# Image rounds of a convolution and attention kernel: five rolled loops written out as straight code

### Which function is being tuned?

```python
x = x + L0(groupnorm(x))      # 16 groups of 2 channels
x = x + L1(groupnorm(x))

def L0(x):                    # wq, wk, wv: 3x3 convolutions, wb: 7x7
    q, k, v, bias = conv(x, wq), conv(x, wk), conv(x, wv), conv(x, wb)
    attn = einsum('bchw,bcjw->bchj', q, k) / 16 + bias
    return einsum('bchw,bcjw->bchj', v, softmax(attn, axis=1))

def L1(x):                    # Fourier layer, 16 x 16 low modes at either end
    x_ft = rfft2(x)
    out_ft = zeros; out_ft[low rows] = mix(x_ft, weights1); out_ft[high rows] = mix(x_ft, weights2)
    return irfft2(out_ft)
```

### What was edited?

All five rolled loops over the images (SyncE, GpSimd, ScalarE, VectorE, TensorE) become Python loops at build time, so every round is emitted as its own instructions, with constant counts and addresses. The rolled loops behind the rounds stay.

```diff
-            with sp.Fori(2, B - 1) as b:
+            for b in range(2, B - 1):
                 iteration(b, True, True, True)
...
-            with pool.Fori(2, B) as b:
+            for b in range(2, B):
                 iteration(b, True, True)
...
-            with act.Fori(1, B - 1) as b:
+            for b in range(1, B - 1):
                 iteration(b, True, True)
...
-            with dve.Fori(1, B - 1) as b:
+            for b in range(1, B - 1):
                 iteration(b, True, True)
...
-            with pe.Fori(1, B - 1) as b:
+            for b in range(1, B - 1):
                 iteration(b, True, True)
```

### What does the profiler show before the change?

One profiled execution on the slowest core, in us unless ns is written; L12 is line 12 of the kernel. 1 busy time (PEld: TensorE's weight loads), 2 busy tenths in 40 slices (PEclk: granted clock), 3 DMA queues, 4 the chain that ended last, 5 costly groups with the idle time before them and its releaser, 6 DMA issues.

```text
span 2539.2 us, 107165 instructions
## 1 busy us (share of the span) xinstructions
PE 2238.7 (88%) x47760; PEld 2128.7 (84%) x47760; DVE 1723.5 (68%) x2958; ACT 957.0 (38%) x1409; POOL 107.3 (4%) x139
## 2 busy tenths in 40 slices
PE   1998999999999999998999999989999999677875
PEld 1998989898999999898989899989999999666442
DVE  5567686867776767777686868677767674655543
ACT  1443344343443434343443444434434343202441
POOL 0000100000000000000000000000000000200000
PEclk9999999999999999999999999999999999878988
DMA  2657475655556464747374656655664656285999
GB/s 79 251 188 263 166 239 200 224 221 198 216 209 240 170 249 167 263 158 277 145 274 176 231 201 224 225 200 216 211 239 172 247 180 226 76 222 108 311 332 327
DMA packets 279485, 540.86 MB, mean 213 GB/s; under 512 B 67424, under 2 KB 199200, under 8 KB 274080
## 3 DMA queue, kind: packets, MB, share of 16 engines
q1 hardware_dynamic: 279072, 534.21, 61.1%
HBM read 118.90 MB, written 69.21 MB: 74 GB/s over the span
## 4 chain that ended last, share of the span: by engine, by line
PE 72%; SPq 8%; DVE 7%; DMA 6%; issue 5%; ACT 1%; POOL 0%; DVEq 0%; POOLq 0%
PE ps L1248 34%; PE ps L1214 19%; PE ps L1263 5%; PE ps L1287 5%; PE ps L1276 3%; DVE st L774 3%; SPq L320 3%; PE ps L1298 2%; DMA xr<-in_x 2%; SPq L446 2%; PE ps L1408 2%; DMA out<-qkvb 1%; PE ps L1384 1%; SPq L287 1%; SPq L426 1%
## 5 line engine op out<-in xcount | busy, mean ns | idle before, releaser
L1214 PE MATMUL ps<-wqg_h,dd 128*128 128x96 f16 x4096 | 565.8, 210 | 82.5 <-issue 49.8
L1248 PE MATMUL ps<-wbo_s,dd 128*128 128x96 f16 (+2 forms) x5120 | 582.3, 198 | 28.7 <-issue 28.7
L1248 PE MATMUL ps<-wbo_l,dd 128*128 128x96 f16 (+2 forms) x5120 | 582.1, 198 | 12.1 <-issue 12.1
L1248 PE MATMUL ps<-wbo_h,dd 128*128 128x96 f16 (+2 forms) x5120 | 583.0, 199 | 2.6 <-issue 2.6
L1214 PE MATMUL ps<-wqg_s,dd 128*128 128x96 f16 x4096 | 565.9, 210 | 0.0
L1214 PE MATMUL ps<-wqg_l,dd 128*128 128x96 f16 x4096 | 565.8, 210 | 0.0
L1248 PEld LDWEIGHTS ps<-wbo_s,dd 128*128 128x128 f16 x5120 | 476.0, 98 | 43.5 <-issue 43.4
L1214 PEld LDWEIGHTS ps<-wqg_h,dd 128*128 128x128 f16 x4096 | 414.0, 101 | 86.1 <-issue 83.1
L1248 PEld LDWEIGHTS ps<-wbo_h,dd 128*128 128x128 f16 x5120 | 480.1, 98 | 0.1
L1248 PEld LDWEIGHTS ps<-wbo_l,dd 128*128 128x128 f16 x5120 | 473.8, 98 | 5.0 <-issue 5.0
L1248 PE MATMUL ps<-wbe_l,dd 128*128 128x64 f16 (+1 forms) x5120 | 438.1, 186 | 9.6 <-issue 9.4
(11 more groups left out here) (141 smaller groups left out, 3556.1 us busy)
## 6 DMA issues: line engine op xcount, KB each, us to landing
dd<-src SPq DMA_DIRECT2D x512, 660.0 KB, 4.6
x_scratch<-sc SPq DMA_DIRECT2D x60, 512.0 KB, 6.0
xin<-in_x SPq DMA_DIRECT2D x32, 608.0 KB, 7.4
xin<-in_x SPq DMA_DIRECT2D x32, 560.0 KB, 7.0
xr<-in_x SPq DMA_DIRECT2D x128, 128.0 KB, 5.6
dt<-in_x SPq DMA_DIRECT2D x128, 128.0 KB, 2.7
src<-x_scratch SPq DMA_DIRECT2D x4, 2048.0 KB, 11.5
v<-x_scratch SPq DMA_DIRECT2D x4, 2048.0 KB, 13.1
```

Of the source, the lines that this page charges most:

```text
L1214: last = mm(ps[:, 2 * k + j, i * T3:(i + 1) * T3], dd[:, at + t:at + t + W], wqg[part][:, ph, :], start=(ph == 1 and i + part == 0), stop= ...
L1248: last = mm(dst, dd[:, at + t:at + t + W], mov, start=start, stop=True, skip_group_check=True)
```

### How long did it take before?

| | before |
|---|---|
| median of 3 runs | 2542.43 us |
| profiled execution | 2541.44 us, span 2539.2 us |
| mean granted clock | 0.958 |
| PE busy | 2238.7 us (88%), 47760 matmuls |
| VectorE busy | 1723.5 us (68%) |
| ScalarE busy | 957.0 us (38%) |
| chain that ended last | PE 72%, SP's queue 8%, VectorE 7%, DMA 6%, issue 5% |
| instruction fetch by DMA | 399 + 14 packets, 6.54 + 0.11 MB |

### What was predicted before the run?

The matmul stream on PE was taken to bound the sixteen image rounds. Removing 14 edges of 4.8 us, 67 us, gives 2475 us; 5 us charged for mid-round issue stops makes 2480 us, range 2464 to 2502.

### What happened to the run time?

Faster: a run takes 2.7% less time than it did.

With all five loops written out the kernel takes 2474.73 us (median of 4 runs, 2464.11 to 2487.38) against 2543.86 us before (median of 4, 2542.18 to 2546.25): a ratio of 0.9734, 95% interval 0.9709 to 0.9759. The profiled execution took 2476.0 us, span 2474.2, which is 65.0 us less than the span before. The runs after lie further apart than those before.

What follows compares the result with a forecast made beforehand.

Steps and rivals of the forecast that it cites:

- The jump's stop and the half clock as the terms of the sum: At each TensorE loop edge: 3.0 us of standstill goes, plus 1.8 us on average from the 48 slow matmuls behind it.
- Fourteen edges: PE's issue waits ahead of line 1214, read as 14 stops of 3 us: 13 jumps back and the exit.
- The 5 us charged for straight code running dry in mid-round: Inside written-out rounds: more issue stops like the 2.48 us one seen in the last round give back 5 us.
- A new wait on the fill of the next image: At some edges PE, arriving 3 us earlier, may meet a dd fill (5.47 us between rounds 0 and 1); nothing charged.
- The way to slower: Straight code fetched worse than a loop: 14 rounds each gain three 2.5 us stops, about 2580 us; slower given 0.04.

### Why was the prediction right in its outcome, and which steps missed?

**The main cause.** What the change won is TensorE's own jump back to the head of its loop, whose body is one whole image round of some 5,800 matmuls and weight loads. Each of the 13 jumps left TensorE standing for 2.96 us and was followed by matmuls at half clock, together 5.04 us at each edge: from the last transform matmul of a round to the first scores matmul of the next were 11.44 us on average before, and are 6.40 us after. 13 x 5.04 = 65.5 us, and the profiled span fell by 65.0 us. That the two agree so closely is partly luck: 5.9 us came back elsewhere in these rounds, and the stretches without a jump happened to be 5.5 us shorter. With TensorE's loop alone written out the kernel took 2474.4 us, the same as with all five (2474.7); with all but TensorE's written out it took 2542.3 us, the same as before (ratio 1.0003, 0.9985 to 1.0020). With two image rounds a trip, hence 6 jumps, it took 2504.6 us, 5.0 us for each jump.

**Why a jump costs that.** It is fetching the code anew, not the jump: with all code straight but a two-trip loop round one wait at each edge, there was no stop and the kernel took 2480.1 us. The packets of the instruction queue that serves TensorE tell the same: 372 with straight code or the short loop, 385 with 6 long jumps, 399 with 13, so two packets of 16 KB more for each long jump and one over. In the trace of the kernel before, at each of the 13 stops one of these packets starts 0.16 to 0.41 us after the last matmul and takes 0.88 to 1.18 us, and TensorE starts again after 2.81 to 3.06 us in all. In the kernel after, no edge has a stop. By the Trainium skill (Runtime: NRT & Kernel Launch, Instruction fetch mechanics) code is fetched in sequence in 16 KiB blocks, and a taken branch to a target outside the blocks held waits for a DMA fetch of it. These traces agree, with 2.96 us for that wait.

**The jump's stop and the half clock as the terms of the sum** (3.0 us and 1.8 us an edge): right in kind, the second a little small. The stop measured 2.96 us, and the slow matmuls 5.04 - 2.96 = 2.1 us: 1.7 us on the first group of 48 (1.8 estimated) and 0.4 us on the 120 matmuls behind it (4.35 us at full clock, up to 5.28 us at an edge), which the estimate left out. In the kernel after the granted clock over the edge from round 5 to 6 is 1.00.

**Fourteen edges:** wrong by one. The prediction counted the loop's exit as a stop. The chain before has 13 such stops of some 3 us, the first at 297.9 us and the last at 1917.8 us, and none at the exit (2054.0 us), whose code lies straight ahead. One edge too many and 0.2 us too little for each nearly cancel, which is luck: 14 x 4.8 = 67 us against 13 x 5.04 = 65.5 us.

**The 5 us charged for straight code running dry in mid-round:** the step that failed in its evidence. It rested on a stop of 2.48 us at 1972.5 us, said to lie in the written-out last round. That round begins only at 2054.0 us; the stop lies in round 14, still in the loop, and two other rounds of the loop have one like it. So it was no evidence that straight code runs out of instructions more than a loop's body does. PE's "issue" waits outside the edges came to 53.5 + 49.8 + 0.4 - 38.4 = 65.3 us before and 42.0 + 18.4 + 1.8 + 0.4 = 62.6 us after; with TensorE's loop alone written out they were 61.6 us. They did move: stops of 2.3 to 3.0 us, about 44 us behind a round's first scores matmul, stand in seven rounds of the chain after and in three before. Something of the charged size did come back in the rounds, 5.9 us, but not as more standing still: PE was busy some 10 us longer with the same matmuls outside the edges, with the clock at the 1.2 GHz level for 41.0 us there against 17.1 before. No run shows that straight code is the cause. With all loops but TensorE's written out, TensorE's code is that of the kernel before, and its trace has 34.1 us at that level outside the edges, and 5.0 us more time there than the kernel before. So it stays open, and that the size fits is luck as far as is known. The two stretches without a jump were 3.3 us shorter each; no run takes that apart.

**A new wait on the fill of the next image:** the prediction held that the chain would not turn to it, and it did not. VectorE's last split of the next image ended at 821.5 us in the round whose edge came at 829.4 us, and the edge shows no wait; all 13 edges there take 6.39 or 6.40 us. The fill of 5.47 us from which the prediction reasoned stands ahead of round 1, which it took for a written-out round; for TensorE it is the first trip of the loop, and no jump leads to it.

**The way to slower** (straight code fetched worse than a loop, with three more stops of 2.5 us a round, 2580 us) did not come: PE's "issue" waits in total fell from 103.7 to 62.6 us.

**The other four loops** were left out of the sum, although the chain had 8% in SyncE's queue and its issues of the residual loads were spaced 0.79 us in the loop and 0.66 us written out. Rightly: written out without TensorE's they won nothing, and with TensorE's written out alone nothing was missing.

The sum gave 2480 us, and 2474.7 us were measured. The difference is as large as the charge of 5 us, but the runs after spread from 2464.1 to 2487.4 us, so the time alone does not say that the charge was the error.

### What carries over to other kernels?

A rolled loop whose body is thousands of instructions can cost its engine a fetch of the loop's head at each jump, here 5 us with 5,800 instructions in the body: look for an "issue" stop of the same length at every trip, count the taken jumps (not the exit), and add the matmuls at half clock behind it. Here it paid only on the engine that set the time; write that one loop out, or put more work in each trip, and leave the others rolled. A jump of a few instructions can stay. Where between a few instructions and 5,800 the cost begins, no run here shows.

### What did the runs show of the hardware that was not expected?

At the edges before, TensorE had been busy almost without a break, and behind a stop of 3.00 us its granted clock was 0.50, the 1.2 GHz level. It did not fall behind every stop. The chain around two stops in the middle of straight code, in the kernel after:

```profile
743.67 2.04 issue
745.71 1.69 PE ps L1214 x36
747.40 3.35 PE ps L1248 x92
750.75 2.38 issue
```

The windows (stretch, its us, busy of each engine, granted clock, DMA share, GB/s) of the second of them and of what follows it show that after 2.38 us of standstill the clock stayed at 1.00:

```profile
750.75:753.13 2.38, 0.01 (x1) 0.00 (x1) 2.25 (x4) 0.00 (x0) 0.00 (x0) 1.00 1.05 355
753.13:757.00 3.87, 3.75 (x50) 3.59 (x51) 2.31 (x4) 0.00 (x0) 0.00 (x0) 1.00 0.94 250
```

Another stop of nearly the same length, in another round of the same kernel, was followed by a mean of 0.61, so the length of the stop alone does not tell:

```profile
1008.24:1010.60 2.36, 0.00 (x1) 0.01 (x1) 2.36 (x5) 0.00 (x0) 0.00 (x0) 1.00 1.00 355
1010.60:1015.00 4.40, 4.40 (x40) 4.40 (x41) 1.81 (x4) 0.00 (x0) 0.00 (x0) 0.61 0.95 253
```

Of the seven mid-round stops of 2.3 to 2.9 us in this kernel, six were followed by means of 0.56 to 0.66 and only the one at 750.75 us by 1.00.

The trace points to late code at these stops too. At each of the seven, a 16 KB packet of TensorE's instruction queue starts between 0.56 us before the stop and 0.51 us into it, 6.8 to 7.8 us behind the packet before it. In six of the seven it takes 0.88 to 1.07 us, no longer than elsewhere (median 0.96), so the transfer was not slow but began late. What held it back was not tested. The DMA engines were busier there than at the edges (shares of 0.78 to 1.06 in the seven stops, against 0.57 to 0.67 in the 13 stops of the kernel before), which would fit a fetch held back by the residual loads, but no run took the loads away.

Where nothing else held them, SyncE's issues of the residual loads came 0.79 us apart with register counts and addresses and 0.66 us with constant ones, and these 0.13 us were hidden.
